# Another prologue, one pattern of hidden units and a half-width last chunk in a fused scan and mixture-of-experts layer

## The chip, the cores and the metric

The kernel runs on one core of a Trainium2 chip. The metric is the device time of one execution in microseconds (us); lower is better.

## The reference

The input x has 2 sequences of 512 tokens of 256 values. Each token is normalised, and the layer returns x plus the sum of two branches on the normalised xn:

```python
xn = layernorm(x)
# branch 1, a selective scan per sequence, state of 16 per channel
x_dbl = xn @ W_xproj.T                       # 64 | B 16 | C 16
delta = softplus(x_dbl[:, :64] @ W_dt.T + b_dt)
h = exp(delta * A) * h + delta * B * xn      # over 512 tokens, 256 channels, 16 states
y = sum_over_states(h * C) + D * xn
# branch 2, feed-forward: 704 shared units, and 8 experts of 176 units
probs = softmax(xn @ Wr); C = probs where among the two largest, else 0
moe = sum_e C[e] * ((silu(xn @ Wg[e]) * (xn @ Wu[e])) @ Wd[e])
shared = sigmoid(xn @ Wsg) * ((silu(xn @ Sg) * (xn @ Su)) @ Sd)
out = x + y + moe + shared
```

All is computed in float32; the products with gate and up weights are split into a high and a low part of each operand, three products in place of one.

## The kernel before

The five engines each run a program written out by hand, and semaphores tie them together. b is a sequence (512 tokens), kc a half of the 256 channels (128 partitions).

The 2112 hidden units (704 shared, 8 x 176) are cut into 17 chunks of 128, in two patterns (`PATTERNS`, L36) by how many units of each owner a chunk holds. A chunk m of a sequence b is one step k of 34 (`FFN`, L42). The steps of sequence 0 for the first four chunks come first, then those of sequence 1, and then both sequences for each further chunk, since four weight slots (`WS`) are held in SBUF.

In a step, PE makes the up product (`up`, 6 matmuls of 512 columns into bank U) and the gate product (`gated`, 6 into bank G); ACT makes the tanh of the gate (`tanh`), DVE the weighted up product (`weigh_up`, with the routing weights `cb`) and the silu (`silu`); POOL multiplies both into `hid` (`hidden`); and PE adds hid times the down weights into the output banks (`down`, 4 pairs of matmuls). `up` of the next step waits for `weigh_up` and `gated` for `silu`, since the banks are used again.

The scan has 32 steps s (2 sequences x 16 states), one in each feed-forward step from k = 2 on (`LEAD`, s = k - 2). POOL makes delta B xn (`drive`, L309), ACT exp(delta A) into PSUM (`decay`, L441), DVE the scan of both halves in place (`scan`, L596) and the product with C (`weigh_h`, L605), and PE transposes the result into the same output banks (`turn_y`, L769, 8 transposes). From step 3 on PE's order in a step is up, gated, turn_y(k - 2), down(k - 1) (L804 to L811). DVE's order is scan, weigh_h for both halves, weigh_up, silu.

Ahead of that stands a prologue: loads, layer norm (DVE, ACT, and POOL for sequence 1, `normalise`), transposes of xn (`turn_x`), the small projection (`project_x`), the router (`logits`, `route` on DVE), replication of the gates over units (`replicate` on POOL, then `turn_gates` on PE and `gates` on ACT), delta by softplus (`full_rank` on PE, `soft_abs`, `soft_exp`, `soft_log` on ACT, `make_delta`, `make_u` on DVE). Sequence 1 goes through the same within the first steps: turn_x(1), project_x(1) and turn_small(1) lie in steps 1 and 2, the router in steps 2 and 3, the softplus in step 2, turn_gates(1) in step 4.

SP issues nearly all DMAs in one written order: the inputs, then in each step a row of B and of C (spread over 128 partitions) and, where a slot comes free (after `down` of the step that last used it), the next chunk's weights. ACT makes the high part of a chunk's weights (`high_w`, L409) and POOL the low part (`low_w`, L283).

At the end DVE adds the output banks to x (`finish`, L629), and SP stores four pieces.

Of the kernel before, what the change touches and what calls it, by code (L numbers as in the profile page):

```python
# [5 lines left out]
ALU = mybir.AluOpType  # L6
# [29 lines left out]
PATTERNS = ((41, 10, 11), (42, 11, 10))  # L36
CHUNKS = 17
FIRST_B = 9
# [11 lines left out]
def pattern(m):  # L50
    return 0 if m < FIRST_B else 1
# [6 lines left out]
def last_k(m):  # L58
    return max(k for k, (c, b) in enumerate(FFN) if c == m)

# [5 lines left out]
def build(nc, x, w, wproj, wdt, alog, dskip, consts, out):  # L66
    ctx = ExitStack()
    with ctx:
# [20 lines left out]
        soft = sb("soft", [P, KC, NB * L])  # L89
# [8 lines left out]
        lower = con[:, P:P + E * E].rearrange("p (a b) -> p a b", a=E)  # L98
# [8 lines left out]
        sm = sb("sm", [P, NT, SM])  # L107
        rmx = sb("rmx", [P, NT])
        lg = sb("lg", [P, NT, SM])
        eg = sb("eg", [P, NT, SM])  # L110
        rsum = sb("rsum", [P, NT, 2])
        pr = sb("pr", [P, NT, E])
        beats = sb("beats", [P, TB, E, E])
        ties = sb("ties", [P, TB, E, E])
        rank = sb("rank", [P, TB, E])
        gate = sb("gate", [P, NT, SM])
        rep = sb("rep", [P, NB, 2, TB, P])
        cb = sb("cb", [P, 2, NB, L])
# [19 lines left out]
        c_in = sems("c_in", 3)  # L138
        stored = sem("stored")
# [8 lines left out]
        xn_pool = sem("xn_pool")  # L148
# [8 lines left out]
        sm_copied = sem("sm_copied")  # L157
        z_ps = sem("z_ps")
        soft_exped = sem("soft_exped")
# [4 lines left out]
        A_ready = sem("A_ready")  # L164
        lg_ready = sem("lg_ready")
        eg_ready = sem("eg_ready")
        gate_ready = sem("gate_ready")
        rep_zero = sem("rep_zero")
# [8 lines left out]
        us_ready = sem("us_ready")  # L177
        th_ready = sem("th_ready")
        ag_ready = sem("ag_ready")
        q_first = sem("q_first")  # L180
        q_ready = sem("q_ready")
        hid_ready = sem("hid_ready")
        down_done = sem("down_done")
        bx_ready = sem("bx_ready")
# [9 lines left out]
        PROJ = (DA, ACC)  # L194
        Z = (ACC, ACC + 2)

# [12 lines left out]
        def gate_up(t, m, which, kc):  # L209
            k = which * KC + kc  # L210
            return t[:, m % WS, k * P:(k + 1) * P]
# [4 lines left out]
        def _(sp):  # L216
# [26 lines left out]

            def store(b):
                for k in range(2):
# [11 lines left out]
            for m in range(1, WS):  # L257
                load_w(m)
            sp.dma_start(dsk[:, :], dskip[None, :].to_broadcast([P, H])).then_inc(dsk_in, 16)
            save_rows(0)  # L260
            for s in range(3):
                load_b(s)
                load_c(s)
            save_rows(1)
            for k in range(NF):
                s = k - LEAD
                if 0 <= s and s + 3 < S:
# [4 lines left out]
                if 0 <= s and s + 3 < S:  # L272
                    load_c(s + 3)
# [5 lines left out]
        def _(pool):  # L279
            def low_w(m):  # L280
                pool.wait_ge(wh_ready, m + 1)
                s = m % WS
                pool.tensor_tensor(wg_l[:, s, :], w_r[:, s, 0:2 * KC * P], wg_h[:, s, :].bitcast(F32), ALU.subtract)\  # L283
                    .then_inc(wl_ready, 1)

            def replicate(b):
                t = tiles(b)
                pool.wait_ge(gate_ready, b + 1)
                if b == 0:
                    pool.wait_ge(rep_zero, 1)  # L290
                for k, (shared, low, high) in enumerate(PATTERNS):
                    a, c = shared, shared + 4 * low
                    d = c + 4 * high
                    r = rep[:, b, k, :, :]
                    pool.tensor_copy(r[:, :, 0:a], gate[:, t, 0:1].to_broadcast([P, TB, shared]))
                    pool.tensor_copy(r[:, :, a:c].rearrange("p t (e f) -> p t e f", e=4),
                                     gate[:, t, 1:5, None].to_broadcast([P, TB, 4, low]))
                    pool.tensor_copy(r[:, :, c:d].rearrange("p t (e f) -> p t e f", e=4),
                                     gate[:, t, 5:9, None].to_broadcast([P, TB, 4, high])).then_inc(rep_ready, 1)
# [18 lines left out]
            def normalise(b):  # L318
                pool.wait_ge(nm_ready, b + 1)
                for t in range(TB * b, TB * b + TB):  # L320
                    pool.tensor_scalar(xn[:, t, :], xt[:, t, :], mv[:, t, 0:1], rs[:, t:t + 1],  # L321
                                       ALU.subtract, ALU.mult).then_inc(xn_pool, 1)

            def weigh(k):
                m, b = FFN[k]
                pool.wait_ge(us_ready, k + 1)
                pool.wait_ge(cb_ready, 2 * b + pattern(m) + 1)
                pool.tensor_tensor(qs[:, k % 2, :], qs[:, k % 2, :], cb[:, pattern(m), b, :], ALU.mult)\  # L328
                    .then_inc(q_first, 1)

            def hidden(k):
                pool.wait_ge(ag_ready, k + 1)
                if k < RAW:
                    pool.wait_ge(q_first, k + 1)
                else:
                    pool.wait_ge(q_ready, k - RAW + 1)
                if k >= 2:
                    pool.wait_ge(down_done, k - 1)
                pool.tensor_tensor(hid[:, k % 2, :], ag[:, k % 2, :], qs[:, k % 2, :], ALU.mult).then_inc(hid_ready, 1)  # L339

            def skip_mul(i):
                t = slice(2 * i, 2 * i + 2)
                if i == 0:
                    pool.wait_ge(dsk_in, 16)
                pool.tensor_tensor(xn[:, t, :], xn[:, t, :], dsk[:, None, :].to_broadcast([P, 2, H]), ALU.mult)\
# [8 lines left out]
            pool.memset(rep[:, :, :, :, :], 0.0).then_inc(rep_zero, 1)  # L354
            for m in range(3):
                low_w(m)
            normalise(1)
            drive_first()
            replicate(0)
            weigh(0)  # L360
            hidden(0)
            drive(1)
            weigh(1)
            hidden(1)
            low_w(3)
            for k in range(RAW, NF):
                s = k - LEAD
                if 0 < s < S - 1:
                    drive(s + 1)
                for m in range(4, CHUNKS):  # L370
                    if first_k(m) - 2 == k:
# [13 lines left out]
        def _(act):  # L385
# [4 lines left out]
            def normalise():  # L390
                act.wait_ge(nm_ready, 1)
                for t in range(2, TB):
# [3 lines left out]
            def turned_x(b):  # L396
                act.wait_ge(xnT_ps, b + 1)
                act.activation(xnT[:, 1, tokens(b)], ps[:, TURNED[b] + 1, :], ACT.Copy).then_inc(xnT_act, 1)

            def high_x(b):  # L400
                act.wait_ge(xnT_dve, b + 1)
# [3 lines left out]
            def high_w(m):  # L405
                act.wait_ge(w_in[m % WS], 16 * (m // WS + 1))
                if m >= WS:
                    act.wait_ge(g_done, last_k(m - WS) + 1)
# [458 lines left out]
```

## Time and profile before

| | |
|---|---|
| median of 3 runs | 223.78 us (223.75 to 224.33) |
| the profiled execution | 224.14 us, its span 221.9 us |
| PE busy | 203.6 us, 92% |
| DVE busy | 191.3 us, 86% |
| POOL busy | 164.9 us, 74% |
| ACT busy | 91.5 us, 41% |
| DMA | mean 119 GB/s |

The span is from the first to the last instruction of the core; the 2.24 us around it belong to the time. Busy shares are means over a prologue and 34 steps that have different limits, so they don't say what ends last in either. A PE row's length holds the drain of the pipeline; the distance from one row's start to the next is what it costs in a stream.

### The profile page before, as it was taken

To read this page: it belongs to the slowest core of one execution; us is meant where nothing else is said; L and a number is where in the kernel's file an instruction comes from. 1 tells how busy PE (TensorE), PEld (TensorE's weight loads), DVE (VectorE), ACT (ScalarE), POOL (GpSimd) and SP (SyncE) were. 2 spreads that over 40 slices of the span, in tenths; PEclk is the share of its full clock that TensorE was granted. 3 is DMA by queue.
4 is the path that set the end of the run, shared out by engine and by line. 5 is a ranking of instruction groups with operands and counts; after the bars stand their busy time and mean duration, and the time that the engine had idled before them with its cause. 6 is when DMAs were issued, how large, how long until landed. Compare 5 with 4: busy or idle time off the path is not lost.

```text
span 221.9 us, 3068 instructions
## 1 busy us (share of the span) xinstructions
PE 203.6 (92%) x1014; PEld 164.9 (74%) x1014; DVE 191.3 (86%) x277; ACT 91.5 (41%) x149; POOL 164.9 (74%) x116
## 2 busy tenths in 40 slices
PE   7695869698799899999999999999999999999992
PEld 3243546587688688888888888888888888888871
DVE  2899845899997999999999998999999999999963
ACT  2698317921533353443434343434343434343310
POOL 4249805968667799999999999998896969696520
PEclk9998599999999999999999999999999999999999
DMA  6919003120215447171725344544526164310005
GB/s 199 337 58 251 0 11 95 50 73 22 95 51 173 123 164 252 24 240 49 211 73 190 107 153 109 154 122 139 172 93 192 68 192 133 113 62 3 0 0 189
DMA packets 14589, 26.31 MB, mean 119 GB/s; under 512 B 1645, under 2 KB 4142, under 8 KB 14574
## 3 DMA queue, kind: packets, MB, share of 16 engines
q1 hardware_dynamic: 14302, 25.86, 38.0%
q10 hardware_dynamic: 272, 0.26, 0.3%
q8 instruction: 8, 0.13, 0.3%
q14 instruction: 7, 0.06, 0.1%
HBM read 24.93 MB, written 1.18 MB: 118 GB/s over the span
## 4 chain that ended last, share of the span: by engine, by line
PE 71%; DVE 14%; issue 5%; POOL 4%; DMA 3%; ACT 1%; POOLq 1%; DVEq 0%; SPq 0%
PE ps L732 35%; PE ps L760 22%; PE ps L769 11%; DVE ps L596 4%; PE ps L700 2%; POOL xn L321 2%; DMA xt<-x 1%; DMA w_r<-w 1%; POOL bx L309 1%; DVE hc L605 1%; DVE gate L579 1%; PE ps L691 1%; DVE stats L514 1%; DVE proj L551 1%; DVE rt L530 1%
## 5 line engine op out<-in xcount | busy, mean ns | idle before, releaser
L596 DVE TENSOR_TENSOR_SCAN ps<-ps,bx 128x512 f32<-128x512 f32 x64 | 78.3, 1223 | 1.0 <-POOL bx L309 1.0
L309 POOL TENSOR_TENSOR bx<-u,bb 128x1024 f32<-128x1024 f32 x31 | 74.4, 2400 | 0.0
L441 ACT ACTIVATE ps<-delta,A 128x512 f32<-128x512 f32 x64 | 44.1, 689 | 65.4 <-DVE hc L605 65.4
L760 PE MATMUL ps<-w_r,hid 128*128 128x256 f32 x272 | 64.6, 380 | 2.4 <-POOL hid L339 2.4
L339 POOL TENSOR_TENSOR hid<-ag,qs 128x512 f32<-128x512 f32 x34 | 44.1, 1296 | 27.5 <-DVE ag L620 27.2
L732 PE MATMUL ps<-xh,wg_h 128*128 128x512 f32 x136 | 60.5, 445 | 0.6 <-DVE qs L613 0.6
L760 PEld LDWEIGHTS ps<-w_r,hid 128*128 128x128 f32 x272 | 49.0, 190 | 9.1 <-issue 3.8
L732 PE MATMUL ps<-xh,wg_l 128*128 128x512 f32 x136 | 53.8, 396 | 0.0
L732 PE MATMUL ps<-xl,wg_h 128*128 128x512 f32 x136 | 53.5, 393 | 0.0
L605 DVE TENSOR_TENSOR hc<-ps,cc 128x512 f32<-128x512 f32 x64 | 44.2, 691 | 2.2
L452 ACT ACTIVATE th<-ps 128x512 f32<-128x512 f32 x34 | 20.3, 597 | 40.1 <-PE ps L732 40.1
L769 PE MATMUL ps<-con,hc 128*128 128x128 f32 x256 | 33.7, 273 | 2.0 <-DVE hc L605 2.0
L620 DVE SCALAR_TENSOR_TENSOR ag<-th,ps 128x512 f32<-128x512 f32 x34 | 23.3, 686 | 13.5 <-ACT th L452 13.5
L769 PEld LDWEIGHTS ps<-con,hc 128*128 128x128 f32 x256 | 29.8, 140 | 6.6 <-DVE hc L605 2.6
L732 PEld LDWEIGHTS ps<-xh,wg_h 128*128 128x128 f32 x136 | 25.9, 190 | 6.4 <-issue 1.5
L732 PEld LDWEIGHTS ps<-xh,wg_l 128*128 128x128 f32 x136 | 25.8, 190 | 5.8
L732 PEld LDWEIGHTS ps<-xl,wg_h 128*128 128x128 f32 x136 | 25.9, 191 | 5.5 <-issue 0.5
L283 POOL TENSOR_TENSOR wg_l<-w_r,wg_h 128x512 fp32r<-128x512 f32 x17 | 21.8, 1282 | 10.8 <-ACT wg_h L409 10.8
L613 DVE TENSOR_TENSOR qs<-ps,cb 128x512 f32<-128x512 f32 x32 | 21.8, 681 | 2.6 <-POOL hid L339 2.6
L409 ACT ACTIVATE wg_h<-w_r 128x512 fp32r<-128x512 f32 x17 | 10.4, 618 | 1.7 <-DMA w_r<-w 1.7
L328 POOL TENSOR_TENSOR qs<-qs,cb 128x512 f32<-128x512 f32 x2 | 2.6, 1279 | 8.8 <-ACT cb L430 8.8
L691 PE MATMUL ps<-con,xn 128*128 128x128 f32 x16 | 3.4, 330 | 5.0 <-POOL xn L321 3.1
(72 smaller groups left out, 110.6 us busy)
## 6 DMA issues: line engine op xcount, KB each, us to landing
bb<-rows SPq DMA_DIRECT2D x32, 256.0 KB, 3.9
cc<-rows SPq DMA_DIRECT2D x32, 256.0 KB, 3.7
w_r<-w SPq DMA_DIRECT2D x17, 384.0 KB, 3.1
out<-xt SPq DMA_DIRECT2D x4, 256.0 KB, 2.2
xt<-x SPq DMA_DIRECT2D x1, 512.0 KB, 5.5
xt<-x ACTq DMA_DIRECT2D x1, 256.0 KB, 3.6
xt<-x SPq DMA_DIRECT2D x1, 256.0 KB, 3.3
dsk<-dskip SPq DMA_DIRECT2D x1, 128.0 KB, 6.6
```

The costliest lines, as they stand in the source:

```text
L283: pool.tensor_tensor(wg_l[:, s, :], w_r[:, s, 0:2 * KC * P], wg_h[:, s, :].bitcast(F32), ALU.subtract)\
L309: pool.tensor_tensor(bx[:, s % 2, :, :], u[:, :, tokens(b)], bs[:, None, :].to_broadcast([P, KC, L]), ALU.mult).then_inc(bx_ready, KC)
L339: pool.tensor_tensor(hid[:, k % 2, :], ag[:, k % 2, :], qs[:, k % 2, :], ALU.mult).then_inc(hid_ready, 1)
L441: act.activation(ps[:, DA + kc, :], delta[:, kc, tokens(b)], ACT.Exp, scale=A[:, kc * N + n:kc * N + n + 1]).then_inc(dA_ready, 1)
L452: act.activation(th[:, k % 2, :], ps[:, G, :], ACT.Tanh, scale=0.5).then_inc(th_ready, 1)
L596: dve.tensor_tensor_scan(ps[:, DA + kc, :], ps[:, DA + kc, :], bx[:, s % 2, kc, :], 0.0, ALU.mult, ALU.add).then_inc(scanned, 1)
L605: dve.tensor_tensor(hc[:, s % 2, kc, :], ps[:, DA + kc, :], cc[:, s % 3, :], ALU.mult)\
L613: dve.tensor_tensor(qs[:, k % 2, :], ps[:, U, :], cb[:, pattern(m), b, :], ALU.mult)\
L620: dve.scalar_tensor_tensor(ag[:, k % 2, :], th[:, k % 2, :], 1.0, ps[:, G, :], ALU.add, ALU.mult)\
L732: last = pe.matmul(ps[:, bank, :], gate_up(wt, m, which, kc), xs[:, kc, tokens(b)], start=kc == 0 and k == 0, stop=kc == KC - 1 and k == 2)
L760: last = pe.matmul(acc(b)[:, j, :], hid[:, k % 2, j * P:(j + 1) * P], w_r[:, m % WS, 2 * KC * P:], start=first and j % 2 == 0, stop=True, ...
L769: last = pe.matmul(acc(b)[:, j, kc * P:(kc + 1) * P], hc[:, s % 2, kc, j * P:(j + 1) * P], ident, is_transpose=True, start=False, stop=Tru ...
```

## The change

One pattern serves all whole chunks: 40 shared units and 11 of each expert, in 16 chunks (`FULL`), so there is one set of routing weights per sequence in place of two. What is left, 64 shared units, is a chunk of half width: its gate and up weights stand side by side in one stationary block, so that one set of 6 matmuls makes both, on 64 partitions each. The weights for its upper half come from `cbs`, four small DMAs from SBUF to SBUF. There are still 34 steps; those with the half chunk are 31 and 33.

Seven weight slots are held, so steps 0 to 6 are sequence 0 and 7 to 13 sequence 1. The scan starts one step earlier (s = k - 1). Steps 1 and 3 use two other banks, so that two steps' products can stand at once. The router's comparison is done on the logits in PSUM (`logits`, `choose`), ahead of delta; the gates of sequence 0 are transposed in step 1. Sequence 1's normalisation moves from POOL to ACT, its transposes to step 4, its projection to the end of step 5, its router to step 6, its gates to step 7, its softplus to steps 7 and 8 on ACT, and delta and u of it to POOL in steps 10, 11, 13 and 15. In steps 2 to 4 PE does down(k - 2) and then turn_y(k - 2); from step 5 on turn_y(k - 1) and then down(k - 1). The last product into hid is DVE's, the first half of the last sum starts after half of the last down products, and the last store goes through ACT's queue.

Not shown below: renamed semaphores, the order of SP (seven slots, weights 4 to 6 between the first rows of B and C, the save of sequence 1's rows in step 8, the four small copies in step 9), and the packing of the weights.

```diff
-PATTERNS = ((41, 10, 11), (42, 11, 10))
-CHUNKS = 17
...
-WS = 4
...
-FFN = [(m, b) for b in range(NB) for m in range(4)] + [(m, b) for m in range(4, CHUNKS) for b in range(NB)]
+SHARED, EACH = 40, 11
+FULL = 16
+CHUNKS = FULL + 1
+HALF = 64
+WS = 7
+
+
+FFN = [(m, b) for b in range(NB) for m in range(WS)] + [(m, b) for m in range(WS, FULL - 1) for b in range(NB)]
+FFN += [(m, b) for b in range(NB) for m in (FULL - 1, FULL)]
...
-LEAD = 2
-RAW = 2
...
-        PROJ = (DA, ACC)
+        PROJ = (DA, ACC + 2)
+        SMALL = (DA + 1, ACC + 3)
         Z = (ACC, ACC + 2)
+
+        def banks(k):
+            return (ACC + 2, ACC + 3) if k in (1, 3) else (G, U)
+
+        def gate_rows(k):
+            return ps[:, banks(k)[0], :] if whole(k) else ps[0:HALF, U, :]
+
+        def up_rows(k):
+            return ps[:, banks(k)[1], :] if whole(k) else ps[HALF:P, U, :]
+
+        def units(t, k):
+            return t[:, k % 2, :] if whole(k) else t[0:HALF, k % 2, :]
...
-            normalise(1)
...
+            pool.memset(eg[:, :, SM + 1:], 0.0).then_inc(eg_set, 1)
+            low_w(0)
+            low_w(1)
+            pool.wait_ge(nm_ready, NB)
+            low_w(2)
+            replicate(0)
...
             hidden(0)
...
+            for k in range(1, NF - 1):
+                if k == 7:
+                    replicate(1)
+                if k < S:
+                    drive(k)
+                for m in range(3, CHUNKS):
+                    if (m == k + 2 if m < WS else k == first_k(m) - 2):
                         low_w(m)
-                if k == 3:
-                    replicate(1)
+                if k in (10, 11):
+                    add_delta(k - 10)
+                if k in (13, 15):
+                    make_u((k - 13) // 2)
                 hidden(k)
-                if k >= 8 and k % 2 == 0 and k < 24:
-                    i = (k - 8) // 4
-                    if k % 4 == 0:
-                        pool.wait_ge(xnT_ps, NB)
+                if 17 <= k <= 31 and k % 2:
+                    i = (k - 17) // 4
+                    if k % 4 == 1:
                         skip_mul(i)
                     else:
                         skip_add(i)
...
+            high_w(1)
...
+            act.activation(A[:, :], A[:, :], ACT.Copy, scale=-1.0).then_inc(A_ready, 1)
             high_w(2)
...
+            soft_abs(0)
+            soft_exp(0)
             router_exp(0)
...
+            soft_log(0)
+            soft_abs(1)
+            soft_exp(1)
+            soft_log(1)
             decay(0, 0)
+            act.preload_act_table_set("exp_and_others")
+            gates(0)
             tanh(0)
             decay(0, 1)
...
             high_w(3)
...
+            normalise(TB, TB + 2)
+            for k in range(1, NF):
+                if k < S:
+                    decay(k, 0)
+                if k == 7:
+                    gates(1)
+                for m in range(WS, CHUNKS):
                     if first_k(m) - 2 == k:
                         high_w(m)
                 tanh(k)
+                if k == 1:
+                    normalise(TB + 2, NT)
...
+                    turned_x(1)
+                if k == 7:
+                    take_z(0)
+                if k < S:
+                    decay(k, 1)
+                if k < 4:
+                    high_w(k + 3)
+                if k == 4:
+                    high_x(1)
+                if k == 5:
+                    copy_proj()
+                if k == 6:
                     router_exp(1)
-                    for kc in range(KC):
-                        soft_abs(1, kc)
-                    for kc in range(KC):
-                        soft_exp(1, kc)
...
+                if k == 7:
+                    take_z(1)
+                if k == 8:
+                    soft_exp_both()
+                    soft_log_both()
+                    act.preload_act_table_set("exp_and_others")
+            act.wait_ge(y_final, 2 * NB)
+            act.dma_start(out.rearrange("(t p) d -> p t d", p=P)[:, NT - 2:, :], xt[:, NT - 2:, :])\
+               .then_inc(stored, 16)
...
+                link(dve.tensor_tensor(differ, small[:, :, None, 0:E].to_broadcast([P, TB, E, E]),
+                                       sm[:, t, :, None].to_broadcast([P, TB, E, E]), ALU.subtract))
+                link(dve.tensor_tensor(beats, differ, above[:, None, :, :].to_broadcast([P, TB, E, E]), ALU.is_gt))
+                link(dve.tensor_reduce(rank, beats, AX.X, ALU.add))
+
+            def choose(b):
...
+                link(dve.tensor_reduce(rsum[:, t, :], eg[:, t, :].rearrange("p t (a e) -> p t a e", a=2), AX.X, ALU.add))
+                dve.reciprocal(rsum[:, t, :], rsum[:, t, :])
+                link(dve.scalar_tensor_tensor(chosen, rank, float(TOPK), eg[:, t, 0:E], ALU.is_lt, ALU.mult))
+                dve.tensor_tensor(gate[:, t, :], chosen, rsum[:, t, 0:1].to_broadcast([P, TB, E]), ALU.mult)\
+                   .then_inc(gate_ready, 1)
...
+            def hidden_last(k):
+                dve.wait_ge(ag_ready, k + 1)
+                dve.wait_ge(q_ready, k + 1)
+                dve.wait_ge(down_done, k - 1)
+                dve.tensor_tensor(units(hid, k), units(ag, k), units(qs, k), ALU.mult).then_inc(hid_last, 1)
...
             roots(1)
...
             logits(0)
+            choose(0)
             for kc in range(KC):
...
+                make_delta(kc)
+                make_u(kc)
+            weigh_up(0)
             silu(0)
...
+            for k in range(1, NF):
+                s = k - 1
+                if s < S:
                     for kc in range(KC):
-                        low_x(1, kc)
-                if k == 3:
-                    route(1)
+                        scan(s, kc)
+                        weigh_h(s, kc)
+                        if k == 5:
+                            low_x(1, kc)
+                else:
+                    finish(0)
                 weigh_up(k)
                 silu(k)
-                if k == 3:
...
-                finish(b)
+                if k == 6:
+                    logits(1)
+                    choose(1)
+            hidden_last(NF - 1)
+            finish(1)
...
+                rows_used = P if whole(k) else HALF
                 for j in range(TB):
-                    last = pe.matmul(acc(b)[:, j, :], hid[:, k % 2, j * P:(j + 1) * P], w_r[:, m % WS, 2 * KC * P:],
+                    if k == NF - 1 and j == 2:
...
+                    last = pe.matmul(acc(b)[:, j, :], units(hid, k)[:, j * P:(j + 1) * P],
+                                     w_r[0:rows_used, m % WS, 2 * KC * P:],
                                      start=first and j % 2 == 0, stop=True, skip_group_check=True)
...
             up(0)
             gated(0)
-            turn_x(1)
             up(1)
-            project_x(1)
+            turn_gates(0)
             gated(1)
-            turn_small(1)
-            up(2)
-            turn_gates(0)
-            gated(2)
-            for kc in range(KC):
-                full_rank(1, kc)
-            down(0)
-            turn_y(0)
-            down(1)
-            for k in range(RAW + 1, NF):
-                s = k - LEAD
+            for k in range(2, 5):
                 up(k)
                 gated(k)
-                if k == RAW + 2:
+                down(k - 2)
+                turn_y(k - 2)
+            turn_x(1)
+            down(3)
+            turn_y(3)
+            for k in range(5, NF):
+                up(k)
+                if whole(k):
+                    gated(k)
+                if k == 6:
+                    turn_small(1)
+                if k == 7:
                     turn_gates(1)
-                turn_y(s)
+                    full_rank(1, 0)
+                if k - 1 < S:
+                    turn_y(k - 1)
                 down(k - 1)
+                if k == 5:
+                    project_x(1)
+                if k == 7:
+                    full_rank(1, 1)
             down(NF - 1)
```

## Rows read from the trace of the kernel before

**Rows 1.** Page, part 4: share of the span by engine in the chain that ended last.
```profile
PE 71%; DVE 14%; issue 5%; POOL 4%; DMA 3%; ACT 1%; POOLq 1%; DVEq 0%; SPq 0%
```

**Rows 2.** Timeline, PE: start us, length us, engine, line, operation, tiles, count, idle before.
```profile
10.23 1.94 PE L700 MATMUL ps<-xnT,wproj_s 128*106 128x512 f32 x4 [0.30 <-DVE xnT L542]
...
14.95 0.80 PE L732 MATMUL ps<-xh,wg_h 128*128 128x512 f32 x1
...
23.71 0.63 PE L732 MATMUL ps<-xl,wg_h 128*128 128x512 f32 x1
...
102.90 0.58 PE L732 MATMUL ps<-xh,wg_h 128*128 128x512 f32 x1
...
105.84 1.03 PE L769 MATMUL ps<-con,hc 128*128 128x128 f32 x8
106.71 1.89 PE L760 MATMUL ps<-w_r,hid 128*128 128x256 f32 x8
...
209.84 0.58 PE L732 MATMUL ps<-xh,wg_h 128*128 128x512 f32 x1
...
215.78 1.97 PE L760 MATMUL ps<-w_r,hid 128*128 128x256 f32 x8 [0.24 <-POOL hid L339]
```

**Rows 3.** Windows: stretch, busy us and count by engine, granted clock, DMA share, GB/s.
```profile
20.00:25.00 5.00, 3.14 (x11) 2.12 (x11) 4.76 (x14) 2.31 (x4) 5.00 (x4) 0.61 0.37 137
...
30.00:35.00 5.00, 2.91 (x18) 2.20 (x18) 4.10 (x9) 0.72 (x2) 0.00 (x0) 1.00 0.19 57
```

**Rows 4.** Timeline, ACT, in the prologue.
```profile
11.40 0.21 ACT L388 ACTIVATE sd<-ve 128x4 f32<-128x4 f32 x1 [0.23 <-DVE ve L522]
...
14.94 0.63 ACT L417 ACTIVATE soft<-soft 128x512 f32<-128x512 f32 x1
15.60 0.63 ACT L421 ACTIVATE soft<-soft 128x512 f32<-128x512 f32 x1
...
19.25 1.28 ACT L452 ACT_TABLE_LOAD   x1
```

**Rows 5.** Timeline, DVE: one step, and the last sum.
```profile
103.80 1.22 DVE L596 TENSOR_TENSOR_SCAN ps<-ps,bx 128x512 f32<-128x512 f32 x1
105.05 0.69 DVE L605 TENSOR_TENSOR hc<-ps,cc 128x512 f32<-128x512 f32 x1
105.66 0.68 DVE L613 TENSOR_TENSOR qs<-ps,cb 128x512 f32<-128x512 f32 x1
106.67 0.69 DVE L620 SCALAR_TENSOR_TENSOR ag<-th,ps 128x512 f32<-128x512 f32 x1 [0.33 <-ACT th L452]
107.27 1.23 DVE L596 TENSOR_TENSOR_SCAN ps<-ps,bx 128x512 f32<-128x512 f32 x1
...
217.88 1.28 DVE L629 TENSOR_TENSOR xt<-xt,ps 128x512 f32<-128x512 f32 x2 [0.93 <-PE ps L760]
```

**Rows 6.** Timeline, POOL: one hid early on, and one later step.
```profile
69.59 1.73 POOL L339 TENSOR_TENSOR hid<-ag,qs 128x512 f32<-128x512 f32 x1
...
87.28 2.40 POOL L309 TENSOR_TENSOR bx<-u,bb 128x1024 f32<-128x1024 f32 x1
89.64 1.28 POOL L283 TENSOR_TENSOR wg_l<-w_r,wg_h 128x512 fp32r<-128x512 f32 x1
91.40 1.27 POOL L339 TENSOR_TENSOR hid<-ag,qs 128x512 f32<-128x512 f32 x1 [0.48 <-DVE ag L620]
92.62 1.29 POOL L351 TENSOR_TENSOR xt<-xt,xn 128x512 f32<-128x512 f32 x1
```

**Rows 7.** Timeline, POOL and DVE, in the prologue.
```profile
13.74 2.56 POOL L283 TENSOR_TENSOR wg_l<-w_r,wg_h 128x512 fp32r<-128x512 f32 x2 [3.01 <-ACT wg_h L409]
...
13.94 1.13 DVE L529 TENSOR_TENSOR rt<-rt,ve 128x4 f32<-128x4 f32 x1
15.10 1.22 DVE L530 TENSOR_SCALAR rt<-rt 128x4 f32<-128x4 f32 x1
```

**Rows 8.** Page, part 6: DMA issues, KB each, us from issue to landing.
```profile
bb<-rows SPq DMA_DIRECT2D x32, 256.0 KB, 3.9
```

More of the change, by code:

```diff
@@ L59, in last_k, with gated_by @@
     return max(k for k, (c, b) in enumerate(FFN) if c == m)
+def gated_by(k):
+    return sum(whole(i) for i in range(k + 1))
 DA, G, U, ACC = 0, 2, 3, 4
@@ L97, in build @@
         ident = con[:, 0:P]
-        lower = con[:, P:P + E * E].rearrange("p (a b) -> p a b", a=E)
+        above = con[:, P:P + E * E].rearrange("p (a b) -> p a b", a=E)
         ones_row = con[0:PR, P + E * E:]
@@ L271, in _ @@
                         load_w(m)
-                if 0 <= s and s + 3 < S:
+                if k == 8:
+                    save_rows(1)
+                if k == 9:
+                    for b in range(NB):
+                        spread_shared(b)
+                if s + 3 < S:
                     load_c(s + 3)
@@ L288, in replicate @@
                 pool.wait_ge(gate_ready, b + 1)
[L289 to L299, printed above, removed]
+                r = rep[:, b, :, :]
+                pool.tensor_copy(r[:, :, 0:SHARED], rsum[:, t, 1:2].to_broadcast([P, TB, SHARED]))
+                pool.tensor_copy(r[:, :, SHARED:P].rearrange("p t (e f) -> p t e f", e=E),
+                                 gate[:, t, :, None].to_broadcast([P, TB, E, EACH])).then_inc(rep_ready, 1)
             def drive(s):
@@ L625, in finish @@
                 dve.wait_ge(y_done, N * (b + 1))
-                dve.wait_ge(down_done, max(k for k in range(NF) if FFN[k][1] == b) + 1)
+                last = max(k for k in range(NF) if FFN[k][1] == b)
                 for k in range(2):
+                    if last == NF - 1 and k == 0:
+                        dve.wait_ge(down_half, 1)
+                    else:
+                        dve.wait_ge(down_done, last + 1)
                     t = slice(TB * b + 2 * k, TB * b + 2 * k + 2)
@@ L831 @@
     down = np.concatenate([f(L0_ffn_Sd), f(L0_ffn_Wd).reshape(E * FE, H), zero.T], axis=0)
-    left = [list(range(FS))] + [list(range(FS + e * FE, FS + (e + 1) * FE)) for e in range(E)]
     order = np.full((CHUNKS, P), empty)
-    for m in range(CHUNKS):
-        shared, low, high = PATTERNS[pattern(m)]
-        at = 0
-        for owner, size in enumerate([shared] + [low] * 4 + [high] * 4):
-            taken, left[owner] = left[owner][:size], left[owner][size:]
-            order[m, at:at + len(taken)] = taken
-            at += size
-    assert not any(left)
-    gu = np.stack([gate, up])[:, :, order].reshape(2, KC, P, CHUNKS, P).transpose(3, 2, 0, 1, 4)
+    for m in range(FULL):
+        order[m, :SHARED] = SHARED * m + np.arange(SHARED)
+        order[m, SHARED:] = (FS + FE * np.arange(E)[:, None] + EACH * m + np.arange(EACH)).reshape(-1)
+    order[FULL, :HALF] = SHARED * FULL + np.arange(HALF)
+    gu = np.stack([gate, up])[:, :, order].reshape(2, KC, P, CHUNKS, P).transpose(3, 2, 0, 1, 4).copy()
+    side_by_side = np.concatenate([gu[FULL, :, 0, :, :HALF], gu[FULL, :, 1, :, :HALF]], axis=2)
+    gu[FULL, :, 0], gu[FULL, :, 1] = side_by_side, 0.0
     gu = gu.reshape(CHUNKS, P, 2 * KC * P)
+    bound = np.tril(np.full((E, E), -np.finfo(np.float32).tiny), -1)
     consts = np.concatenate([np.eye(P, dtype=np.float32),
-                             np.tile(np.tril(np.ones((E, E), np.float32), -1).reshape(1, E * E), (P, 1)),
+                             np.tile(bound.reshape(1, E * E), (P, 1)),
                              np.arange(P)[:, None] == R], axis=1).astype(np.float32)
```

393 lines of the change are left out of this document (187 added, 206 removed).

## The prediction

> **What bounds the kernel now.** I read the chain of waits first: 71% of what ended last is PE's [rows 1]. Then PE's timeline, for the step: from step 13 (start 102.90) to step 33 (209.84) there are 20 steps of 5.347 us [rows 2]. Within one, the up and gate products take 2.94 (102.90 to 105.84), the 8 transposes 0.87 (to 106.71), the down products the rest, 1.54; PE is never idle there. DVE's timeline shows the runner-up: from one row's start to the next 1.25 for a scan, 0.61 for a product with C, 0.61 for the weighted up product, 0.60 for the silu; with two scans a step is 2 x 1.86 + 1.21 = 4.93, and the 0.33 idle before the silu is a wait for the tanh [rows 5]. So the late steps belong to PE and can only lose matmuls. The early ones do not: step 11 would begin at 102.90 - 2 x 5.35 = 92.2, and between the first up product at 14.95 and there [rows 2] lie 77.3 us. Their work is 11 x 2.94 of products, 9 x 0.87 of transposes, 10 x 1.54 of down products and about 7 for sequence 1 and the gates: 62.5. Some 15 us are waits and a low clock (a mean of 0.61 from 20 to 25, with PE busy 3.14 of 5 [rows 3]). That is what the change can win.
>
> **The change part by part.** I walk the new order with durations of these rows. k is a step; its scan has number k - 1.
>
> *Up to the first up product* nothing that PE waits for moves: it starts at 14.95 again [rows 2].
>
> *Steps 0 to 4.* ACT's line sets the first weighted product. From the second square root (11.40 [rows 4]): high part of weights 1 (0.55), table load 1.3, two small operations on A, high part of weights 2, about 14.5; abs and exp of delta's first half 1.3, the router's exp 0.15, log 0.65, second half 1.9: 18.5; decay 0.7; table load 1.3 (as the row at 19.25); the gates' copy 0.6: 21.1. DVE's router (12 small operations, under 4 us) and POOL's copies are done by 18.8, the gate transposes by 20, so ACT is last. The first B row is needed when u exists, 19.3; posted at about 14.6 as now, it lands 3.9 later [rows 8], 18.5: hidden by 0.8. Then weighted product and silu, and the first scan starts at 22.4. From here DVE is the bound: 4.93 a step puts the scans of steps 1 to 4's successors at 27.3, 32.3, 37.2 and 42.2 (step 5). PE, with two pairs of banks, does steps 0 to 4 beside that, and waits about 0.5 for the first weighted product, 0.3 for POOL's low weights in step 3 (drive 2.4, low 1.3, hid 1.25 in order [rows 6]) and 0.4 before turn_y(3). PE's own sum from 14.95: 5 x 2.94, four downs 6.2, four turn_y 3.5, gate transposes 0.43, turn_x(1) 0.87: 25.7, with waits 26.9: step 5 starts at 41.9.
>
> *Steps 5 to 10.* Step 5: DVE has two more subtractions (1.2), so its second product with C ends at 46.7, where PE stands since 45.3: wait 1.35; down, then the projection 1.94 [rows 2]; step 6 at 50.6. Step 6: ACT's copy of the projection is done at 51.3 (its wait holds up only step 6's decay and tanh, which are not wanted before 53.6), so the small transposes start behind the gate products at 53.6; DVE then does the router, 3 us, after the silu at 54.9: scan of step 7 at 57.9. PE: 2.94 + 0.43 + 0.87 + 1.54, step 7 at 56.5. Step 7: gates 0.43, two full-rank products 0.97 each (half of the projection's row, as many columns), wait 0.45 for the product with C at 61.7; step 8 at 64.7. Step 8 is 5.35, step 9 at 70.0, step 10 at 75.4. ACT's two long operations and two table loads in step 8 (2 x 1.15 + 2 x 1.3 = 4.9) hold the decay and the tanh of step 9 to 75.1; DVE waits 2 us, PE only 0.9, in step 10. Step 11 starts at 81.6 in place of 92.2: a gain of 10.6.
>
> *Steps 11 to 30* have the same order and distances as now (the index of the scan is one lower, and all that makes and uses it with it): 20 x 5.347, step 31 at 188.5. POOL has three operations in nearly each step (delta, u, low weights or skip): 2.37 + 1.25 + 1.25 = 4.9 of 5.35 [rows 6]; hidden by 0.45. ACT has 0.6 more per step than it needs; the weights come two or more steps early, SP's wait for `down` in steps 8 to 14 delays a C row that is needed two steps later. No cost.
>
> *The half chunk and the end.* Steps 31 and 33 lose 6 matmuls each, 1.47 us. Not shown in the trace are down products with 64 rows: between half of 1.54 and all of it; the nearest rows have 128 rows, and I take all; the other end is 0.77 less for each of two, and only the last counts fully. In step 31 PE has just 1.47 + 0.87 + 1.54 = 3.9 of work and DVE 4.93, so PE waits 0.75 for the product with C; step 32 at 193.2, step 33 at 198.6, its up products to 200.1, down(32) to 201.7; DVE's weighted product, silu and last product end at 202.2: last down at 202.3 where it was 215.78 [rows 2]. Then 2.10 to the last sum (217.88 - 215.78 [rows 2, 5]), but one of 0.69 in place of two, and 2.74 from its end to the span's end as now (221.9 - 219.16): 202.3 + 2.1 + 0.7 + 2.75 = 207.85. With 2.24 around the span 210.1; the profiled execution was 0.36 above the median of 223.78, so **209.7**.
>
> *A rule against one place.* DVE's small operations beside POOL's: one that took 0.16 elsewhere stands at 1.13 and ends with POOL's first low-weights operation, the next at 1.22 with the second [rows 7]. The new order makes POOL hold its third low-weights operation, and the gates' copies behind it, until that chain is over (14.8; step 2 wants those weights at 21.8), but the chain still starts at 13.5, just where the second one ends by my walk. The Trainium skill ("SBUF — State Buffer", section "Who interferes with whom") says that a DVE operation with two SBUF inputs, or in a mode that takes both ports, and a GpSimd one that reads SBUF exclude each other for a whole instruction, and that one with at most one SBUF input outside such a mode does not; the two rows agree with the first half. By that rule the sum stays at 209.7, or is 1.2 higher where the second low-weights operation comes late; by the rows alone it could be that for any small operation, the router's too.
>
> **The rivals.**
> A. *Fewer waits.* The waits of the walk sum to 0.5 + 0.3 + 0.4 + 1.35 + 0.45 + 0.9 + 0.75 + 0.6 = 5.25. For it: DVE's stretch contains slack in no row, so little goes. Without any: 204.5.
> B. *The clock falls again* around 22 to 28, as now at 20 to 25. A matmul row is then 0.63 in place of 0.39 [rows 2]: 0.24 each, about 10 of them before it rises: 2.4, 212.1. Against: the 30 to 35 window has PE busy 2.91 of 5 and still 1.00 [rows 3], and my longest wait is 1.35.
> C. *DVE and POOL in each other's way.* Roots(1) behind one or two low-weights operations, 1.2 each [rows 7], delays the router, ACT's line and so the first scan; u and its consumers beside POOL stretch once (a hid took 1.73 in place of 1.27 [rows 6]), 0.5 a time. One to four us: 211 to 214.
> D. *Slower: POOL becomes the bound.* Place: its three operations a step in the 21 steps 10 to 30. It costs only above 5.35 a step; to lose the whole gain of 14 the three must take 6.0, 1.1 above the 4.9. A hid stretched to 1.73 shows 0.46 more; all three stretched so make 6.3 a step, 21 x 0.95 = 20 us lost: 230. Against: 0.48 idle before hid in a three-operation step [rows 6], and DVE has no operation with both inputs in SBUF left in these steps.
> E. *The early steps win nothing*, because a row of B or weights come late and the line shifts as a whole; only the half chunk is left: 2.9 less 1.4 of waits, 222.
>
> **How the numbers follow.** The forecast, with 207.5 to 212 about it: 0.57. A 0.12, B 0.10, C 0.14, D 0.03, E 0.04. The range leaves out E, D, half of A's lower end and the end of C: 205.5 to 214.5. What a measurement of this kernel can tell from no change is about 0.3%, 0.7 us; all but D, and a little of E, is faster by more: faster 0.96, within 0.01, slower 0.03.
>
> **What would show it.** Step 11's up product at 81.6 (92.2 before), step 31's at 188.5, the distance between still 5.347; first scan at 22.4; idle rows of PE under 1.5 each, the longest before turn_y(4); clock 1.00 from 20 on; no POOL row between that ends after its drive is needed. Wrong if the early steps hold more than 8 us of waits, or if a step after 11 is longer than 5.4.

## The result, and the profile after

210.42 us, the median of four runs (210.36 to 210.56), beside 223.97 for the kernel before on the same chip (223.75 to 224.33): a ratio of 0.939 [0.938, 0.941]. The profiled execution took 210.36, with a span of 208.2 (before: 221.9).

First the page, part 1, and the shares by engine of the chain of work that ended last, which answer to [rows 1]:

```profile
PE 198.6 (95%) x994; PEld 160.7 (77%) x994; DVE 182.2 (87%) x265; ACT 93.3 (45%) x151; POOL 155.1 (74%) x106
...
PE 68%; DVE 18%; issue 5%; ACT 5%; DMA 2%; DVEq 0%
```

PE's share of the chain has not risen (71% before), and DVE has 18%. That is not PE's idle time: from 20.70 to 46.05 the chain runs through DVE's rows of steps 1 to 5 while PE still has other work, and only at its end does PE stand and wait, 1.28. PE's timeline (start, length, idle before) shows the places; the rows answer to [rows 2]:

```profile
14.76 0.79 PE L803 MATMUL ps<-xh,wg_h 128*128 128x512 f32 x1
...
21.53 0.47 PE L803 MATMUL ps<-xh,wg_h 128*128 128x512 f32 x1 [0.18 <-DVE qs L683]
...
41.29 0.48 PE L803 MATMUL ps<-xh,wg_h 128*128 128x512 f32 x1
...
46.05 0.65 PE L857 MATMUL ps<-con,hc 128*128 128x128 f32 x4 [1.28 <-DVE hc L669]
...
49.59 0.80 PE L803 MATMUL ps<-xh,wg_h 128*128 128x512 f32 x1
...
78.28 0.66 PE L857 MATMUL ps<-con,hc 128*128 128x128 f32 x4 [0.36 <-DVE hc L669]
...
80.31 0.58 PE L803 MATMUL ps<-xh,wg_h 128*128 128x512 f32 x1
...
188.18 0.58 PE L803 MATMUL ps<-xh,wg_h 128*128 128x512 f32 x1
...
191.07 0.66 PE L857 MATMUL ps<-con,hc 128*128 128x128 f32 x4 [0.71 <-DVE hc L669]
191.56 1.89 PE L847 MATMUL ps<-w_r,hid 128*128 128x256 f32 x8
193.10 0.58 PE L803 MATMUL ps<-xh,wg_h 128*128 128x512 f32 x1
...
197.04 1.99 PE L847 MATMUL ps<-w_r,hid 64*128 64x256 f32 x8
198.96 0.50 PE L803 MATMUL ps<-xh,wg_h 128*128 128x512 f32 x1
...
202.93 1.96 PE L847 MATMUL ps<-w_r,hid 64*128 64x256 f32 x8 [0.58 <-DVE hid L696]
```

Step 11 begins at 80.31 where the sum of before had 92.2: 11.9 won in the early steps. From there to step 31 (188.18) are 20 steps of 5.394, not 5.347: 0.94 lost. From step 31 to the last down products are 14.75 in place of 16.63 (199.15, worked out from step 33's 209.84 less 2 x 5.347, to 215.78): 1.9 won. Behind them, to the end of the span, 5.3 in place of 6.1. Together -11.9 + 0.9 - 1.9 - 0.8 = -13.7, the difference of the spans. The windows that answer to [rows 3] show the clock at its upper level (2.4 GHz) where it had been 0.61:

```profile
20.00:25.00 5.00, 4.82 (x21) 3.65 (x20) 4.74 (x6) 4.30 (x9) 4.23 (x3) 1.00 1.05 402
...
30.00:35.00 5.00, 5.00 (x28) 4.30 (x27) 4.93 (x7) 2.47 (x5) 4.95 (x4) 1.00 0.36 105
```

The first scan, on DVE:

```profile
21.90 1.23 DVE L660 TENSOR_TENSOR_SCAN ps<-ps,bx 128x512 f32<-128x512 f32 x1
```

### The profile page after: what moved, and what is told of

Same layout as the page of the kernel before. It is cut to its first block, busy times and chain, and to the rows that moved or that the text cites. A ratio compares the mean times of both kernels' runs of the same rounds, so it can differ in the third digit from the quotient of the medians.

```text
span 208.2 us, 3016 instructions
## 1 busy us (share of the span) xinstructions
PE 198.6 (95%) x994; PEld 160.7 (77%) x994; DVE 182.2 (87%) x265; ACT 93.3 (45%) x151; POOL 155.1 (74%) x106
## 4 chain that ended last, share of the span: by engine, by line
PE 68%; DVE 18%; issue 5%; ACT 5%; DMA 2%; DVEq 0%
PE ps L803 34%; PE ps L847 21%; PE ps L857 10%; DVE ps L660 9%; DVE ag L689 2%; PE ps L774 2%; DVE hc L669 2%; DMA xt<-x 2%; PE ps L784 1%; ACT ps L495 1%; ACT th L505 1%; DVE qs L683 1%; DVE stats L582 1%; ACT L565 1%; PE ps L763 1%
## 5 line engine op out<-in xcount | busy, mean ns | idle before, releaser
L847 PE MATMUL ps<-w_r,hid 128*128 128x256 f32 (+1 forms) x272 | 64.5, 380 | 0.6 <-DVE hid L696 0.6
L356 POOL TENSOR_TENSOR hid<-ag,qs 128x512 f32<-128x512 f32 (+1 forms) x33 | 42.0, 1274 | 28.7 <-DVE ag L689 28.4
L803 PE MATMUL ps<-xh,wg_h 128*128 128x512 f32 x132 | 58.7, 444 | 0.2 <-DVE qs L683 0.2
L847 PEld LDWEIGHTS ps<-w_r,hid 128*128 128x128 f32 (+1 forms) x272 | 49.3, 190 | 6.8 <-issue 1.1
L505 ACT ACTIVATE th<-ps 128x512 f32<-128x512 f32 (+1 forms) x34 | 20.2, 594 | 35.8 <-PE ps L803 35.7
L689 DVE SCALAR_TENSOR_TENSOR ag<-th,ps 128x512 f32<-128x512 f32 (+1 forms) x34 | 23.3, 685 | 11.8 <-ACT th L505 11.6
L323 POOL TENSOR_TENSOR wg_l<-w_r,wg_h 128x512 fp32r<-128x512 f32 (+1 forms) x17 | 21.1, 1244 | 10.7 <-ACT wg_h L441 9.4
L441 ACT ACTIVATE wg_h<-w_r 128x512 fp32r<-128x512 f32 (+1 forms) x17 | 10.3, 605 | 0.2 <-DMA w_r<-w 0.2
L863 PE MATMUL ps<-warm 128*128 128x512 bf16 x22 | 7.3, 490 | 1.3 <-POOL warm L382 1.3
L863 PEld LDWEIGHTS ps<-warm 128*128 128x128 bf16 x22 | 2.6, 121 | 5.3 <-issue 3.3
```

Of the source, the lines that this page charges most:

```text
L323: pool.tensor_tensor(wg_l[:, s, 0:n], w_r[:, s, 0:n], wg_h[:, s, 0:n].bitcast(F32), ALU.subtract)\
L356: pool.tensor_tensor(units(hid, k), units(ag, k), units(qs, k), ALU.mult).then_inc(hid_ready, 1)
L505: act.activation(units(th, k), gate_rows(k), ACT.Tanh, scale=0.5).then_inc(th_ready, 1)
L689: dve.scalar_tensor_tensor(units(ag, k), units(th, k), 1.0, gate_rows(k), ALU.add, ALU.mult)\
L803: last = pe.matmul(ps[:, bank, :], gate_up(wt, m, part * KC + kc), xs[:, kc, tokens(b)], start=kc == 0 and k == 0, stop=kc == KC - 1 and k ...
L847: last = pe.matmul(acc(b)[:, j, :], units(hid, k)[:, j * P:(j + 1) * P], w_r[0:rows_used, m % WS, 2 * KC * P:], start=first and j % 2 == 0 ...
```

## The experiments

Each ran beside the kernel before on its chip (medians 223.3 to 223.75 there). Two of them, on the logarithm and the router, ask for single steps of the prediction; the others for where the time is.

**Transposes behind the down products again**, from step 5 on:

```diff
+                down(k - 1)
                 if k - 1 < S:
                     turn_y(k - 1)
-                down(k - 1)
```

> From step 5 on PE's down products of the step before stand ahead of its transposes again; all else as in the changed kernel. Theory 1, that the transposes' waits for DVE's product with C are exposed (four of them, 2.6 us summed: 1.3 in step 5, 0.2 in step 7, 0.4 in step 9, 0.7 in step 31) and the down products' unit columns are ready long before: the four go, about 0.3 comes back before the down products, 207.5 to 208.5 beside 210.4. Theory 2, that the new order is what gives DVE its buffers back in time: the waits move to DVE and to the last step, 210.4 or more. Theory 3, that nothing of it is on the path because the end is set by DVE's last row: 210.4.

Measured: 207.31 (207.18 to 207.62; 0.926 [0.924, 0.929] of before), 3.1 under the changed kernel. PE's waits (total, times, longest) in the changed kernel:

```profile
PE ps L857 <- DVE hc L669: 2.6, 4, 1.3
...
PE ps L847 <- DVE hid L696: 0.6, 1, 0.6
```

The end of the same list in this run (the two rows left out above it, and the second and third shown, are waits of the prologue), and the shares of the chain:

```profile
PE ps L847 <- DVE hid L696: 0.6, 1, 0.6
PE ps L784 <- DVE proj L620: 0.4, 1, 0.4
PE ps L774 <- DVE xnT L610: 0.3, 1, 0.3
PE ps L803 <- DVE qs L683: 0.2, 1, 0.2
```

```profile
PE 90%; DMA 3%; DVE 2%; ACT 1%; SPq 1%; issue 1%; DVEq 0%; ACTq 0%
```

All four waits for DVE's product with C are gone and no other came: the down products cover them. Theory 1, with 0.2 more than it had. The 3.1 is more than the 2.6 of waits: steps 5, 7 and 10 are each shorter by 0.2 to 0.3 more than their wait (step 5 falls from 8.30 to 6.79 for a wait of 1.28); there the transposes no longer stand in two groups. So putting the transposes ahead costs 3.1, and the rest of the change is worth 16.4 (207.31 beside 223.75 on this chip).

**The last chunk at full width:**

```diff
-    return FFN[k][0] < FULL
+    return True
...
```

(Not shown: the weights' columns and packing follow, and the four small copies are left out.)

> The last chunk is computed at full width: steps 31 and 33 have 12 up and gate products and full tiles (24 of its units are weighted otherwise than in the reference; the copies of C for the half chunk are left out). Theory 1, that half of PE's saving in step 31 is lost in its wait for the product with C: step 31 is 1.47 - 0.7 = 0.8 longer, step 33 and the end behind it 0.9 to 1.5: 212.0 to 212.7 beside 210.4. Theory 2, that the whole of both halves counts: 2 x 1.47 = 2.94, 213.3 or more. Theory 3, that DVE's rows set these steps anyway: under 211.2.

Measured: 211.68 (211.63 to 212.12), 1.26 above the changed kernel, between theories 1 and 3. The trace says why. Its step 31 and step 33, and the last down products:

```profile
188.08 0.58 PE L800 MATMUL ps<-xh,wg_h 128*128 128x512 f32 x1
...
198.87 0.58 PE L800 MATMUL ps<-xh,wg_h 128*128 128x512 f32 x1
...
204.24 1.97 PE L844 MATMUL ps<-w_r,hid 128*128 128x256 f32 x8 [0.50 <-DVE hid L693]
```

Steps 31 and 32 take 10.79 at full width and 10.78 (188.18 to 198.96) with the half chunk: six products of 0.2325 less, 1.40, won nothing. Of it 0.71 went into the wait, 0.2 into the transposes, which stand in two groups around it, and some 0.5 into the down products of 64 rows: they last from 197.04 to the next step's start at 198.96, 1.92, where 128 rows take 1.54 [rows 2], and begin 0.1 late. The half chunk pays in step 33 alone, 1.3.

**Sequence 1's normalisation on POOL again**, behind its third low weights (and off ACT):

```diff
+            for t in range(TB, NT):
+                pool.tensor_scalar(xn[:, t, :], xt[:, t, :], mv[:, t, 0:1], rs[:, t:t + 1],
+                                   ALU.subtract, ALU.mult).then_inc(xn_pool, 1)
...
-            normalise(TB, TB + 2)
```

> Sequence 1's normalisation goes from ACT back to POOL, behind its second low weights; all else as in the changed kernel. Theory 1, that the first scan's start sets all of steps 1 to 5 and PE cannot make it up: the four operations put POOL's replication and first drive about 3 us later, the first scan starts at 24.5 to 25 in place of 21.9, and the end moves with it, 213 to 214, up to 215.5 if PE's clock falls in the longer wait. Theory 2, that the second pair of banks gives PE enough to do meanwhile: under 211.2.

Measured: 213.17 (213.15 to 213.65), 2.75 more, in the range of theory 1. PE's waits, the first scan and the window:

```profile
21.77 0.73 PE L798 MATMUL ps<-con,rep 128*128 128x128 f32 x4 [2.10 <-POOL rep L332]
...
48.59 0.66 PE L858 MATMUL ps<-con,hc 128*128 128x128 f32 x4 [0.31 <-DVE hc L670]
```

```profile
24.44 1.23 DVE L661 TENSOR_TENSOR_SCAN ps<-ps,bx 128x512 f32<-128x512 f32 x1
```

```profile
20.00:25.00 5.00, 3.23 (x11) 2.65 (x12) 1.77 (x3) 2.24 (x5) 4.60 (x6) 0.72 1.02 380
```

The gates come late, PE stands for 2.1, and the granted clock falls to 0.72 in that window. The first scan is 2.54 late (24.44 against 21.90). Step 5 is 3.5 late on PE (44.81), and about 1 of that is won back in its wait for C (1.28 becomes 0.31). That wait ends at 48.59 in place of 46.05, again 2.54 late: what PE waits for there has kept just the delay of the first scan, so DVE's chain sets the loss, and PE's extra 1 is hidden.

**One pair of banks** in steps 1 and 3, as everywhere else, with the gate transposes ahead of step 1:

```diff
-            return (ACC + 2, ACC + 3) if k in (1, 3) else (G, U)
+            return (G, U)
...
```

(Not shown: PE's waits in steps 1 to 4 follow. The gate transposes have to move, since step 1's up product would otherwise wait for a weighted product that waits for them.)

> Steps 1 and 3 use the same pair of PSUM banks as the others; PE's up and gate products wait for the weighted product and the silu of the step before, and the gate transposes of sequence 0 stand ahead of step 1's products. Theory 1, that PE is nearly saturated up to step 11 and what it does not do beside the prologue is late for good: steps 1 and 2 are done 3 to 4 us later, 213.4 to 214.5 beside 210.4. Theory 2, that DVE bounds steps 1 to 5 and PE catches up beside it: under 211.2.

Measured: 214.76 (213.58 to 215.31), 4.3 more. The first product of step 1:

```profile
21.40 0.76 PE L803 MATMUL ps<-xh,wg_h 128*128 128x512 f32 x1 [2.65 <-DVE qs L683]
21.96 0.63 PE L803 MATMUL ps<-xl,wg_h 128*128 128x512 f32 x1
```

```profile
21.76 1.23 DVE L660 TENSOR_TENSOR_SCAN ps<-ps,bx 128x512 f32<-128x512 f32 x1
```

PE waits 2.65 for the weighted product of step 0, and behind it runs at the lower level (1.2 GHz): a row is 0.63, as in [rows 2], and the granted clock is 0.57 from 20 to 25 and 0.74 from 25 to 30. Step 5 is 5.65 late (46.94), step 6 only 4.15 (53.74): the wait of 1.28 between is gone. The first scan is not late here (21.76 against 21.90), so this loss is PE's own. The extra pair is thus worth 4.3, by keeping PE fed up to the first scan.

**Sequence 1 without logarithm and table loads:**

```diff
-                act.activation(soft[:, :, :], soft[:, :, :], ACT.Ln, bias=1.0).then_inc(soft_ready, 1)
+                act.activation(soft[:, :, :], soft[:, :, :], ACT.Exp, scale=-1.0).then_inc(soft_ready, 1)
...
-                    act.preload_act_table_set("exp_and_others")
```

> The changed kernel with sequence 1's logarithm replaced by a second exponential, so that step 8 has no table loads (the delta of sequence 1 isn't the reference's). Theory 1, that only what PE waits for counts, 0.4 before the transposes of step 9: 210.0. Theory 2, that DVE's wait of 1.4 for the tanh in step 9 counts: 209.0. Theory 3, that all of ACT's saving (2 table loads, 2.6) counts: 207.8.

Measured: 209.86 (209.68 to 210.16), 0.56 less: theory 1. DVE's wait for the tanh in step 9 was 1.43 in the changed kernel, and 0.38 here, but PE's step 10 got shorter by only 0.59 (5.98 to 5.39): its own wait of 0.36, and the split of the transposes about it. Its start and the next one here:

```profile
74.73 0.58 PE L802 MATMUL ps<-xh,wg_h 128*128 128x512 f32 x1
...
80.12 0.58 PE L802 MATMUL ps<-xh,wg_h 128*128 128x512 f32 x1
```

**The router's differences in SBUF** (the normalised input's last tile is overwritten, so the skip term of that tile isn't the reference's):

```diff
+            if b:
+                differ = xn[:, NT - 1, :].rearrange("p (t a b) -> p t a b", t=TB, a=E)
```

> The changed kernel with the router's differences of sequence 1 in SBUF in place of PSUM; then the comparison after them (0.43 at 55.16) reads two tiles in SBUF while POOL's product for hid (54.38 to 55.65) stands beside it. Theory 1, that a DVE operation with both inputs in SBUF waits for a POOL operation's end: the comparison's row is 0.8 to 1.0 long and ends about 0.4 behind POOL's, the scan of step 7 is 0.5 later, the time 210.4 to 210.9. Theory 2, that any small operation is served beside POOL's: 0.43 and 210.4.

Measured: 210.74 (2 runs). The comparison in the changed kernel, on DVE's timeline, and then, here, the operation before it, the comparison and the next scan, with POOL's product for hid:

```profile
55.16 0.43 DVE L644 TENSOR_TENSOR ps<-ps,con 128x256 f32<-128x256 f32 x1
```

```profile
54.76 0.41 DVE L644 TENSOR_TENSOR xn<-ps,sm 128x256 f32<-128x256 f32 x1
55.20 0.78 DVE L646 TENSOR_TENSOR ps<-xn,con 128x256 f32<-128x256 f32 x1
...
57.18 1.22 DVE L662 TENSOR_TENSOR_SCAN ps<-ps,bx 128x512 f32<-128x512 f32 x1
```

```profile
54.43 1.27 POOL L358 TENSOR_TENSOR hid<-ag,qs 128x512 f32<-128x512 f32 x1 [2.89 <-DVE ag L691]
```

POOL's hid stands from 54.43 to 55.70 here; the comparison with two SBUF inputs ends 0.28 behind it, the operation before it (one PSUM, one SBUF input, 0.41) isn't held up. Theory 1, and the scan is 0.39 late (56.79 before).

**The longer step.** In the changed kernel the up and gate products stand 232.5 ns apart, in the late steps before 228.5; transposes and down products are as they were. Six kernels move tiles in SBUF and change nothing else against their base, by one free tile at one of these two places (8 words are 32 bytes, 24 are 96, 56 are 224). At the first, all tiles behind it move; at the second, the high and low weights alone:

```diff
         cbs = sb("cbs", [P, NB, L])
+        shift = sb("shift", [P, 8])
...
+        shift = sb("shift", [P, 56])
         wg_h = sb("wg_h", [P, WS, 2 * KC * P], F32R)
```

> The kernel with the down products ahead of the transposes (207.3), and 32 bytes of every partition left free behind the gates' copies, so that all tiles after it, the weights' high and low parts among them, begin at a multiple of 64 bytes as they do in the kernel before; in the changed kernel they begin 32 bytes past one. Theory 1, that the place of the weights makes the up and gate products' spacing 232.5 ns in place of 228.5: 228.5 again, 5.347 for a step, 396 x 4 ns = 1.6 less, 205.7. Theory 2, that the spacing has another cause: 232.5 and 207.3.

> The kernel before, with 32 bytes of every partition left free at the same place, so that its weights begin 32 bytes past a multiple of 64. Theory 1 (place of the weights): its late steps have products 232.5 ns apart and are 5.394 long in place of 5.347, about 1.4 longer in all, 225.2. Theory 2 (another cause): 5.347 and 223.8.

> The kernel with the down products ahead of the transposes (207.3), and 96 bytes of every partition left free just ahead of the weights' high parts, so that high and low parts alone begin at a multiple of 128 bytes, as in the kernel before; 32 bytes past one gave a spacing of 232.5 ns, 64 bytes past one 233.5. Theory 1, that what counts is whether the loaded weights' rows begin at a multiple of 128 bytes: spacing 228.5, a step of 5.347, 205.7. Theory 2, that it is another tile's place or another thing: 232.5 and 207.3.

> The same with the 96 free bytes behind the gates' copies, so that every tile from the B rows to the weights moves by 96 bytes. Theory 1, the weights' rows alone: 228.5 ns, 205.7, as the kernel with the weights alone moved. Theory 2, that the place of a tile that another engine reads or writes beside PE is what counts (rows, states, hidden units): 228.5 and 205.7 here only. Theory 3, neither: 232.5 and 207.3 in both.

> The kernel with the down products ahead of the transposes, and 224 bytes of every partition left free just ahead of the weights' high parts: high and low parts then stand, within 1024 bytes, where the kernel before has them. Theory 1, that the place of the loaded weights within 1024 bytes (against that of the normalised input, which never moved) sets the spacing: 228.5 ns, a step of 5.347, 205.6. Theory 2, that it doesn't: 232 to 233.5 and 207.0 to 207.4.

> The same with the 224 free bytes behind the gates' copies: every tile from the B rows to the weights stands, within 1024 bytes, where the kernel before has it. Theory 1, that the place within 1024 bytes of the weights or of another of these tiles sets the spacing: 228.5 ns, 5.347, 205.6 (only here, if it is another tile's). Theory 2, that it is the distance between tiles or something else that a shift doesn't change: 232 to 233.5 and 207.0 to 207.4 in both.

Measured, with the distance from the input's high part to the weights' high part (the low part's is the same), modulo 1024; "first" is the kernel of the first experiment. The distance is counted from the tiles' declared sizes, each rounded up to 32 bytes; no run shows the addresses themselves:

| kernel | distance, bytes | step, us | time, us |
|---|---|---|---|
| before | 768 | 5.347 | 223.3 to 223.97 |
| before, all +32 | 800 | 5.394 | 225.48 (224.71 to 225.69) |
| first | 544 | 5.394 | 207.31 |
| first, all +32 | 576 | 5.404 | 207.44 |
| first, weights +96 | 640 | 5.388 | 207.09 |
| first, all +96 | 640 | 5.390 | 207.16 |
| first, weights +224 | 768 | 5.340 | 205.73 (205.69 to 205.86) |
| first, all +224 | 768 | 5.367 | 206.37 (206.19 to 206.57) |

Two successive step starts of the kernel before with 32 bytes, then of the best kernel:

```profile
103.46 0.58 PE L733 MATMUL ps<-xh,wg_h 128*128 128x512 f32 x1
...
108.86 0.58 PE L733 MATMUL ps<-xh,wg_h 128*128 128x512 f32 x1
```

```profile
152.24 0.48 PE L804 MATMUL ps<-xh,wg_h 128*128 128x512 f32 x1
...
157.58 0.48 PE L804 MATMUL ps<-xh,wg_h 128*128 128x512 f32 x1
```

32 free bytes alone turn the old kernel's 5.347 into 5.394; 224 bytes ahead of the weights alone turn the new one's into 5.340. The granted clock is 1.00 from 100 to 180 in all eight. So the cause is the place of the weights, not the order of work. Multiples of 64 or 128 bytes, my first two guesses, are not the condition. The 768 bytes that the fast cases share may be, and so may any multiple of 256, which would fit as well; no other value was fast, but few were tried. That moving the other tiles too makes the step 0.027 longer shows that a second tile's place has a part, and which one stays open, as does the mechanism. The kernel with the weights moved, 205.73, is the fastest here: 0.920 [0.919, 0.922] of before.

## Why the prediction was right

**Early steps** (forecast 10.6, measured 11.9): right, and point by point. First up product 14.76, as forecast nearly unmoved; first scan 21.90 (22.4); step 5 at 41.29 (41.9), step 6 at 49.59 (50.6), step 8 at 63.33 (64.7), step 11 at 80.31 (81.6). The longest wait is the one named, before the transposes of scan 4, 1.28 for 1.35; step 10's is 0.36 for 0.9. The waits for low weights in step 3 and before the transposes of scan 3 never came, 0.7 of the 5.25 of waits in the sum; step 5 began only 0.6 early all the same, and steps 5 and 7 gave 0.4 each. One step of the path was another: I had ACT's line end last before the gates' copy, but ACT stood idle for PE's gate transposes, which wait behind step 1's up products:

```profile
19.99 0.60 ACT L482 ACTIVATE cb<-ps 128x512 f32<-128x512 f32 x1 [0.22 <-PE ps L797]
```

It is a near tie of 0.22, so the number came out. The experiments on POOL and on the banks show what this gain rests on: the first scan must not start late (2.75), and PE must be fed up to it (4.3). What else makes up the 11.9, the one pattern and the later place of sequence 1's work, was not taken apart.

**Steps 11 to 30** (20 x 5.347): the order was right, the size was not, 20 x 0.047 = 0.94. I took the distance as belonging to the instructions; it belongs to the place of the weights too, and the new tile sizes moved them. My sign "the distance between still 5.347" did not come.

**The half chunk and the end.** Step 31's wait of 0.75 was 0.71. "I take all" for the down products of 64 rows was my upper bound and still too low: 1.92 for 1.54. Step 32 was therefore 5.86 long, over the 5.4 that I had named as a sign of being wrong behind step 11, the last down products came at 202.93 for 202.3, and the last sum on DVE began 1.24 behind them for 2.1, but took 1.45 for 0.7, since its two parts still stand behind each other:

```profile
204.17 1.45 DVE L708 TENSOR_TENSOR xt<-xt,ps 128x512 f32<-128x512 f32 x2 [1.38 <-PE ps L847]
```

The span ends 5.3 behind the last down products (5.55). The errors, -1.3 early, +0.9 in the steps, +0.7 from step 31 to the end and +0.4 for the distance between the profiled execution and the median, leave 210.4 for 209.7. That they have both signs is luck: by size they are 3.3, and the sum is off by 0.7.

**The rivals.** A (fewer waits) did not come true here: PE still waits 3.4 behind its first up product. That they could mostly go is shown by the order of the first experiment (207.31). B: the clock was 1.00 in every window from 10 to 40. C: one DVE operation of the prologue was stretched, the second half of u, 1.36 long beside POOL's first drive at 18.66, and it is hidden behind ACT's copy of the gates. The weighed place came out on the side of 209.7: the roots of sequence 1 end at 14.51 with 0.16 each, and POOL's held operation starts behind them:

```profile
14.35 0.16 DVE L600 SCALAR_TENSOR_TENSOR nm<-mv,rs 128x4 f32<-128x4 f32 x1
```

```profile
14.59 1.28 POOL L323 TENSOR_TENSOR wg_l<-w_r,wg_h 128x512 fp32r<-128x512 f32 x1 [1.31 <-DVE nm L600]
```

Nor were the router's small operations held up beside that one of POOL, which lasts to 15.87; each has an input in PSUM:

```profile
15.44 0.43 DVE L644 TENSOR_TENSOR ps<-ps,con 128x256 f32<-128x256 f32 x1
```

The router experiment shows the lock itself, 0.78 with two SBUF inputs and 0.41 with one. Both agree with what the Trainium skill ("SBUF — State Buffer", "Who interferes with whom") states of the two cases. D: in steps 11 to 15, of three operations each, POOL stands idle before each hid, 0.52 to 0.54 (0.48 in [rows 6]), and PE waits for no hid of POOL's in the whole kernel:

```profile
84.89 1.27 POOL L356 TENSOR_TENSOR hid<-ag,qs 128x512 f32<-128x512 f32 x1 [0.54 <-DVE ag L689]
```

E is refuted by step 11, at 80.31 for 92.2.

## What to carry to other kernels

When a rearranged prologue lets the engine that sets the time start its steady work sooner, walk its new order instruction by instruction with the old durations: here the starts came out within 1.4 us, and the gain is what no longer stands idle. Put the work whose input is ready longest (here the down products) ahead of the work that waits for the other engine's newest result. And a change of tile sizes moves every tile behind it: compare the spacing of the same instruction in both traces before blaming the order.

## What was unexpected of the hardware

- The spacing of a stream of products depends on where its loaded weights stand in SBUF: 227 to 233.5 ns at the same granted clock (1.00 from 100 to 180); 1.6 us over this kernel, from 207.31 to 205.73.
- Down products with 64 rows cost more than with 128 (1.92 against 1.54 for eight). The extra stands at the two changes of shape: the weight loads of the eight last 1.59, as with 128 rows (1.60), but the first starts 0.17 after the transposes' last, and the next step's comes 0.33 after theirs, where the full-width run shows no idle time on either side:

```profile
197.04 1.59 PEld L847 LDWEIGHTS ps<-w_r,hid 64*128 64x128 f32 x8 [0.17 <-issue]
198.96 0.19 PEld L803 LDWEIGHTS ps<-xh,wg_h 128*128 128x128 f32 x1 [0.33 <-issue]
```

The Trainium skill ("TensorEngine Tiling (Array Packing)", "Key Properties") says that changing the tiling mode drains TensorE; these two gaps, 0.5 in all, agree, if 64 rows are such a mode here, which no trace tells.
